# Sparse product in two layers: groups of 1536 sorted edges, a block of 128 table columns in one of four tiles of 32 places

### What does this kernel compute?

```python
N, D, B, L, NNZ, LAYERS = 12500, 128, 1024, 50, 200000, 2
def spmm(h):
    return jax.ops.segment_sum(adj_val[:, None] * h[adj_col], adj_row, num_segments=N)
h = acc = E                      # adj_row is sorted, adj_col is random
for _ in range(LAYERS):
    h = _l2norm(spmm(h))
    acc = acc + h
graph_item_embs = acc / (LAYERS + 1)
hidden = graph_item_embs[items]
seq_hidden = jnp.take_along_axis(hidden, alias_inputs[..., None], axis=1)
...                              # attention over L positions gives sess_emb
select = W_K * _l2norm(sess_emb)
scores = select @ _l2norm(graph_item_embs).T
```

### What does the change do?

A period is now six direct groups of 1024 edges and three sorted ones of 1536, 10,752 edges; there are 18 periods, and six direct groups stand alone ahead of the first. Each sorted group is sorted for itself: a block of 128 table columns gets one of four tiles of 32 places, and a chunk of 128 places takes four blocks, gathered by four matmuls at four positions of the array with one one-hot instead of two. That makes 25 chunks a group, 75 a period, in 21 units of three or four. Their sums go to 128 rows at a time, one bank for each sorted group, and each is added to the accumulator by itself. The sort ranks by a one-hot of 98 blocks, a 12 x 12 comparison within a partition and matmuls over all twelve columns. The loads of the edges and of the groups' first and last rows follow the new shape. Some VectorE additions and products are written as scalar_tensor_tensor. The fallback for groups that don't fit is rewritten for both group sizes.

```diff
-    DIRECT = 9
-    PART = 4
-    SPAN = DIRECT + PART
+    DIRECT = 6
+    PART = 3
+    BQ = 12
+    BE = P * BQ
+    SPAN = DIRECT * GE + PART * BE
+    PERIODS = NNZ // SPAN
+    ALONE = (NNZ - PERIODS * SPAN) // GE
...
-    CB = 2 * P
-    BLK = -(-N // CB)
-    RW = 288
+    TILE = 32
+    LANES = P // TILE
+    BLK = -(-N // P)
+    CH = -(-BLK // LANES)
+    CHUNKS = PART * CH
     CU = 4
-    TS = 32
-    UNITS = -(-BLK // CU)
+    PU = -(-CH // CU)
+    UNITS = PART * PU
...
 def block_rows
                 for c, b in enumerate(chunks(u)):
-                    for h in range(2):
-                        for s in range(0, P, TS):
-                            last = mm(brow_ps[s:s + TS, c * D:(c + 1) * D], oh[:, h, c * P + s:c * P + s + TS],
-                                      gnat_b[:, 2 * b + h, :], start=h == 0, stop=h == 1, tile_position=(0, s))
+                    for j in range(LANES):
+                        at = slice(j * TILE, (j + 1) * TILE)
+                        last = mm(brow_ps[at, c * D:(c + 1) * D], oh[:, c * P + j * TILE:c * P + (j + 1) * TILE],
+                                  gnat_b[:, min(b % CH * LANES + j, BLK - 1), :], start=True, stop=True,
+                                  tile_position=(0, j * TILE))
...
 def block_sums
-                    last = mm(bsum_ps, brows[:, u % 2, c * D:(c + 1) * D], bsel[:, u % 2, c, :],
-                              start=b == 0, stop=b == BLK - 1)
+                    last = mm(banks[PART_BANK[u // PU]], brows[:, u % 2, c * D:(c + 1) * D], bsel[:, u % 2, c, :],
+                              start=b % CH == 0, stop=b % CH == CH - 1)
...
 def sort_sums
                     for a in range(PART):
-                        mm(order_ps[:, a, :], before, order[:, a * Q + Q - 1, :], start=True, stop=a == 0)
-                        for x in range(a):
-                            last = mm(order_ps[:, a, :], every, order[:, x * Q + Q - 1, :], start=False, stop=x == a - 1)
+                        for r in range(BQ):
+                            last = mm(order_ps[:, a, :], before, block_hot[:, a * BQ + r, :], start=r == 0, stop=r == BQ - 1)
...
-                    for c in range(4):
-                        last = mm(slots_ps, slot_hot[:, e % 2, c, :], recs[:, e % 2, c, :],
-                                  start=e == 0 and c == 0, stop=e == EIGHTHS - 1 and c == 3)
+                    for c in range(PIECE):
+                        last = mm(slots_ps[:, a, :, :], slot_hot[:, e % 2, c, :], recs[:, e % 2, c, :, :],
+                                  start=part + c == 0, stop=part + c == BQ - 1)
...
 def distances, one_hots
-                for h in range(2):
-                    nc.scalar.activation(dist[:, h, 0:n], bcol_ps[:, 0:n], ACT.Abs, bias=minus_lane[:, h:h + 1]
-                                         ).then_inc(dist_done, 1)
+                nc.scalar.activation(dist[:, 0:n], bcol_ps[:, 0:n], ACT.Abs, bias=minus_lane).then_inc(dist_done, 1)
...
-                nc.scalar.activation(oh[:, :, 0:n], dist[:, :, 0:n], ACT.Relu, bias=plus_one[:, 0:1], scale=-1.0
+                nc.scalar.activation(oh[:, 0:n], dist[:, 0:n], ACT.Relu, bias=plus_one[:, 0:1], scale=-1.0
...
 pool
-                with pool.Fori(0, ITERS) as i:
+                with pool.Fori(0, NDIRECT // SETS) as i:
...
 vector, the sort of one group of a period (new)
+            def sort_hot(n, a):
+                es = slice(a * BQ, (a + 1) * BQ)
+                dve.wait_ge(sort_step, sort_at(n, 1))
+                v.tensor_tensor(block_hot[:, es, :], eblock_i[:, es].unsqueeze(2).broadcast_to([P, BQ, BLK]),
+                                iota[:, 0:BLK].unsqueeze(1).broadcast_to([P, BQ, BLK]), ALU.is_equal).then_inc(sort_step, 1)
...
+            def sort_ranks(n, a):
+                es = slice(a * BQ, (a + 1) * BQ)
+                dve.wait_ge(order_done, n + 1)
+                dve.wait_ge(sort_step, sort_at(n, S_CODES))
+                v.tensor_tensor(block_hot[:, es, :], block_hot[:, es, :],
+                                order_ps[:, a, :].unsqueeze(1).broadcast_to([P, BQ, BLK]), ALU.mult).then_inc(sort_step, 1)
+                dve.wait_ge(sort_step, sort_at(n, S_CODES + 2 * a + 1))
+                v.tensor_reduce(erank[:, es], block_hot[:, es, :], AX.X, ALU.add).then_inc(sort_step, 1)
```

More of the change, by code:

```diff
@@ L126, in session_graph_scores @@
         sel = take(SETS * Q * W).rearrange("p (s w) -> p s w", w=W)
[L127 to L132, removed]
+        rowrel = take(COLUMNS)
+        val = take(COLUMNS)
+        col = take(COLUMNS).bitcast(I32)
+        oh = take(CU * P)
+        iota = take(P)
+        dist = take(CU * P // 2).bitcast(F16)
         place_f = take(P)
@@ L146, in session_graph_scores @@
         lane = take(1)
-        minus_lane = take(2)
+        minus_lane = take(1)
         plus_one = take(1)
+        nwin_i, nwide_i = (take(NG, 1).bitcast(I32) for _ in range(2))
         take = carve(temps)
@@ L340, in chunks @@
         def chunks(u):
[L342 to L357, removed]
@@ L359, in session_graph_scores, with chunks_done, units_of, direct_group @@
-        S_ORDER, S_RANK, S_CODE, S_ALL = 15, 22, 53, 58
+            first, end = (CH * x // PU for x in (u % PU, u % PU + 1))
+            return range(u // PU * CH + first, u // PU * CH + end)
+        def chunks_done(layer, u):
+            return layer * PERIODS * CHUNKS + u // PU * CH + CH * (u % PU) // PU
+        def units_of(m):
+            return range(UNITS * m // DIRECT, UNITS * (m + 1) // DIRECT)
+        def direct_group(i, m):
+            return i * GP + (ALONE + m if m < DIRECT else ALONE + GP + m - DIRECT)
@@ new lines, in direct_col, with part_group, part_col, direct_use @@
+        def direct_col(i, m):
+            return i * QP + (ALONE * Q + (m * Q if m < DIRECT else QP + (m - DIRECT) * Q))
+        def part_group(i, k):
+            return i * GP + (ALONE + DIRECT + k)
+        def part_col(i, k):
+            return i * QP + ((ALONE + DIRECT) * Q + k * BQ)
+        def direct_use(layer, i, m):
+            j = (ALONE + m) % SETS
+            return i * STEPS + (used(layer, j) + (ALONE + m) // SETS)
+        LAST_PART, PART_0, PART_1 = 1, 4, 7
+        DIRECT_ADD = (2, 3, 5, 6, 8, ADDS)
@@ new lines, in session_graph_scores, with add_place, bank_free @@
+        DIRECT_BANK = (0, 1, 0, 3, 0, 2)
+        PART_BANK = (2, 1, 3)
+        def add_place(layer, i, place, first=False):
+            return i * ADDS + acc_at(layer, ALONE - 2 + place + (first and place == 0))
+        def bank_free(layer, i, m, first):
+            if first and m < 2:
+                return acc_at(layer, ALONE - 1 + m)
+            if m in (0, 1):
+                return add_place(layer, i, (DIRECT_ADD[4], PART_1)[m] - ADDS) + 1
+            return add_place(layer, i, (DIRECT_ADD[0], LAST_PART, DIRECT_ADD[2], PART_0)[m - 2], first) + 1
@@ L367, in session_graph_scores @@
-        SORT_SECOND = {"prepare": 2, "rank": 3, "eighths": {3: (0,), 4: (1, 2), 5: (3, 4), 6: (5, 6), 7: (7,)},
-                       "decode": 7, "place": 8}
+        SORT = {"columns": 0, "hot": (1, 2, 3), "order": 4, "pairs": 4, "codes": 5, "ranks": (6, 7, 8), "slots": 9,
+                "ninths": {10: (0, 1), 11: (2,), 12: (3, 4), 13: (5,), 14: (6, 7), 15: (8,)}, "decode": 17, "place": 18}
+        SORT_ALONE = {"columns": 0, "hot": (0, 0, 0), "order": 0, "pairs": 0, "codes": 0, "ranks": (1, 1, 1), "slots": 1,
+                      "ninths": {2: (0, 1, 2), 3: (3, 4, 5), 4: (6, 7, 8)}, "decode": 4, "place": 5}
@@ L452, in table_blocks @@
                              ).then_inc(s, 16)
[L454 to L465, removed]
+            head(adj_col, col, loaded["cols0"])
+            bounds(first_i, 0, loaded["first"])
+            head(adj_row, row_i, loaded["edges0"])
+            head(adj_val, val, loaded["edges0"])
+            for src, dst, k in ((adj_col, col, "cols0"), (adj_row, row_i, "edges0"), (adj_val, val, "edges0")):
+                edges(src, dst, 0, EARLY, loaded[k])
+            bounds(last_i, -1, loaded["last"])
             for x in range(PIECES):
@@ L558, in slow_gathers, with slow_group @@
             def slow_gathers(table):
+                def slow_group(g, c, columns):
+                    windows = pool.value_load(nwin_i[0:1, bass.ds(g, 1)], min_val=0, max_val=NB)
+                    with pool.If(windows > 0):
+                        m = pool.snap(slow_groups, min_val=0, max_val=2 * NG)
+                        pool.wait_ge(sl_group, m + 1)
+                        pool.sem_inc(pool_go, 1)
+                        nc.gpsimd.tensor_copy(idx_flat[:, 0:columns], col[:, bass.ds(c, columns)]).then_inc(sl_idx, 1)
+                        pool.wait_ge(sl_idx, m + 1)
+                        pool.sem_inc(pool_go, 1)
+                        for k in range(BQ):
+                            x = k % columns
+                            gather(gath[:, k, :], table, idx_flat[:, x:x + 1], sl_landed)
```

(132 more changed lines are left out.)

578 lines of the change are left out of this document (276 added, 302 removed).

### What did one profiled run look like?

One profiled execution on the slowest core, in us unless ns is written; L12 is line 12 of the kernel. 1 busy time (PEld: TensorE's weight loads), 2 busy tenths in 40 slices (PEclk: granted clock), 3 DMA queues, 4 the chain that ended last, 5 costly groups with the idle time before them and its releaser, 6 DMA issues.

```text
span 3324.8 us, 96080 instructions
## 1 busy us (share of the span) xinstructions
PE 2724.9 (82%) x35021; PEld 2224.6 (67%) x35022; DVE 1885.9 (57%) x5953; ACT 1416.1 (43%) x2927; POOL 2388.9 (72%) x2376
## 2 busy tenths in 40 slices
PE   4889888889888888985988888898888889925767
PEld 3777767667777667773877777777777777714434
DVE  7566656655666656643556556555566455425444
ACT  2444434434344333441545445444445445423444
POOL 7677777777777777775777777777777777647640
PEclk8999999999999999995999999989899999856778
DMA  9222222222222222224222222222222222259995
GB/s 148 48 53 57 52 53 56 54 54 58 53 53 57 57 51 58 55 56 130 55 64 73 64 73 66 70 63 70 61 73 70 63 72 72 57 72 93 140 152 190
DMA packets 221278, 242.13 MB, mean 73 GB/s; under 512 B 118062, under 2 KB 169352, under 8 KB 220776
## 3 DMA queue, kind: packets, MB, share of 16 engines
q0 software_dynamic: 78976, 168.25, 25.0%
q1 hardware_dynamic: 141800, 67.10, 7.4%
HBM read 190.32 MB, written 44.87 MB: 71 GB/s over the span
## 4 chain that ended last, share of the span: by engine, by line
POOL 62%; issue 22%; PE 9%; DMA 3%; DVE 2%; ACT 1%; POOLq 0%; DVEq 0%; SPq 0%; ACTq 0%
POOL arena L546 59%; POOL gnat L546 3%; PE win L647 2%; PE py L636 2%; DMA gnat<-gm_scratch,cidx 2%; DMA arena<-gm_scratch,cidx 1%; PE win L615 1%; PE pt L680 0%; PE py L820 0%; DMA arena<-h_scratch,idx_ring 0%; PE py L615 0%; DVE arena L1207 0%; ACT temps L948 0%; POOLq L583 0%; PE win L853 0%
## 5 line engine op out<-in xcount | busy, mean ns | idle before, releaser
L546 POOL DMA_INDIRECT arena<-in_L_rec_E,idx_ring x1084 | 1149.1, 1060 | 346.9 <-issue 328.1
L546 POOL DMA_INDIRECT arena<-h_scratch,idx_ring x1084 | 1047.7, 967 | 353.7 <-issue 328.2
L1229 DVE TENSOR_SCALAR stages<-arena,stages 128x288 f32<-128x288 f32 x1470 | 549.2, 435 | 790.3 <-PE win L647 780.5
L647 PE MATMUL win<-stages 128*128 128x288 f32 x2940 | 824.3, 423 | 0.0
L636 PE MATMUL py<-gnat,arena 128*32 128x128 f32 x23520 | 780.8, 288 | 4.0 <-ACT arena L928 4.0
L636 PEld LDWEIGHTS py<-gnat,arena 128*32 128x32 f32 x23520 | 665.0, 116 | 57.6 <-issue 12.7
L1207 DVE TENSOR_SCALAR arena<-arena 128x128 f32<-128x128 f32 x2176 | 592.2, 363 | 175.5 <-issue 113.4
L647 PEld LDWEIGHTS win<-stages 128*128 128x128 f32 x2940 | 532.2, 192 | 196.4 <-issue 71.2
L615 PE MATMUL win<-arena 128*128 128x128 f32 x2896 | 467.2, 311 | 202.6 <-issue 72.8
L615 PEld LDWEIGHTS win<-arena 128*128 128x128 f32 x2896 | 407.9, 216 | 254.6 <-issue 106.2
L914 ACT ACTIVATE arena<-pm,stages 128x512 f16<-128x512 f32 x780 | 474.6, 659 | 131.4 <-PE pm L625 124.3
(11 more groups left out here) (211 smaller groups left out, 1884.8 us busy)
## 6 DMA issues: line engine op xcount, KB each, us to landing
scores<-stages SPq DMA_DIRECT2D x24, 768.0 KB, 22.3
arena<-in_L_rec_E,idx_ring POOLq DMA_INDIRECT x1084
arena<-h_scratch,idx_ring POOLq DMA_INDIRECT x1084
gm_scratch<-temps SPq DMA_DIRECT2D x48, 256.0 KB, 2.5
h_scratch<-temps SPq DMA_DIRECT2D x24, 256.0 KB
small<-in_L_rec_E SPq DMA_DIRECT2D x24, 256.0 KB
scores<-arena SPq DMA_DIRECT2D x8, 768.0 KB, 4.7
arena<-gm_scratch,cidx POOLq DMA_INDIRECT x100, 15.4
```

The lines of the kernel that those rows point to most:

```text
L546: nc.gpsimd.indirect_dma_start(dst, None, src, bass.IndirectOffsetOnAxis(ap=index, axis=0)).then_inc(s, 16)
L647: last = mm(bsum_ps, brows[:, u % 2, c * D:(c + 1) * D], bsel[:, u % 2, c, :], start=b == 0, stop=b == BLK - 1)
L1229: v.tensor_scalar(bsel[:, u % 2, c, :], iota, brow[:, at], bval[:, at], ALU.is_equal, ALU.mult).then_inc(bsel_ready, 1)
```

### How long did it take before?

| what | value |
|---|---|
| median of 3 executions | 3306.37 us (3299.12 to 3307.23) |
| profiled execution, its own time | 3326.93 us |
| profiled span | 3324.8 us |
| TensorE busy | 2724.9 us (82%) |
| weight loads busy | 2224.6 us (67%) |
| GpSimd busy | 2388.9 us (72%) |
| VectorE busy | 1885.9 us (57%) |
| ScalarE busy | 1416.1 us (43%) |
| chain that ended last | GpSimd 62%, issue 22%, TensorE 9%, DMA 3% |
| gathers, line 546 | 1084 for each layer |

### Faster or slower?

The edit cost 2.0% of the run time.

The changed kernel takes 3374.0 us (3365.7 to 3386.9) where the kernel before, beside it, took 3306.8 us: a ratio of 1.020, 95% interval [1.016, 1.025]. The prediction was 3060 us.

The account below looks back on a forecast made before the run. GpSimd's gathers were taken as the limit, with TensorE close behind. Fewer gathers would free 449 us, but TensorE becomes the limit at some 95% busy, so half is kept, about 245: 3,060 us, between 2,960 and 3,190.

Parts of the forecast that it names:

- the 449 us: Both layers: 168 fewer gathers each would give back 232 + 217 = 449 us if GpSimd stayed the limit.
- The gathers: GpSimd's indirect gathers fall to 916 a layer, 1,264 and 1,184 us, and the limit passes to TensorE.
- TensorE's work: TensorE's work does not shrink with the gathers: about 1,300 us is kept in layer 0 and 1,220 in layer 1.
- column spreads: TensorE's column spreads go from 1,470 to 2,700, adding 131 us.
- direct sums: TensorE's sums of directly gathered rows lose 672 passes of 0.161 us, 108 us less.
- one-hot gathers: TensorE's one-hot gathers go from 23,520 to 21,600 passes, 64 us less.
- sums of chunks: On TensorE, 2,940 passes of 288 columns, 824 us, become 5,400 of 128 columns, 869 us: 45 us more.
- The sort's matmuls: Finer sorting adds an estimated 50 us in layer 0, taken from the same TensorE passes.
- at some 95% busy the layers take about 1,370 and 1,280 us: With TensorE as the limit, the layers take these times against 1,490 and 1,400 us; half of 449 us is kept.
- the flat 5%: The idle share left to TensorE in both layers by taking it as some 95% busy.
- the finer sort: Layer 0's finer sorting, put at 50 us more as an estimate from TensorE's passes.
- The way named for the other side: Every unit serialises its steps, about 4.1 us; 378 make 1,550 us a layer, kernel about 3,510 us; slower had chance 0.08.

### Why was the prediction wrong?

**The main cause.** The change takes 336 gathers off GpSimd, which had set the pace, but it makes the streams of the other engines longer by more than the slack they had. With every second gather left out, the kernel before takes 2989 us, where it takes 3296 us whole, and the changed one 3327 us: the kernel before had 307 us of slack behind its gathers, and the change added 338 us to what lies behind them. So nothing was left of the 449 us that the fewer gathers free on GpSimd. The 31 us over the slack and the 36 us that the changed kernel still pays to late gathers are the 2% that was lost.

**The gathers: right.** The forecast had them stop being the limit, and they did: GpSimd waits 494 us for ScalarE's index copies, that is for sets of buffers whose rows TensorE has not yet summed, where it waited 21 us before. Leaving out half of them in the changed kernel gives back only 1.1%.

**TensorE's work: near on the page, by luck.** The forecast summed the rows to about 54 us more work, for 2,780 us; the page shows 2730 us for 2725. Term by term the column spreads cost +134 us for a forecast +131, the direct sums -123 for -108. The one-hot gathers gave back nothing (780.4 us for 780.8) where 64 us were forecast, and the sums of chunks came out even (825 us for 824) where 45 us more were forecast. The sort's matmuls took 72 us more (214 us for 142) where 50 were forecast. (The times of such groups overlap, so they don't add up to the page's total.) But busy time of the kernel before was not its work: with half its gathers left out the same number of passes shows 2571 us instead of 2725. The likely reasons, which no run tells apart, are passes that run between late gathers and passes at the lower clock (the mean granted clock went from 0.90 to 0.92). Against 2571 the changed kernel, with half its gathers out too, has 2715: 144 us more.

A part of this is the fill of the chunks. A chunk of 128 places now holds 61 edges (4608 in 75) where it held 84 (4096 in 49), so a layer has 1350 chunks for 735. A chunk became cheaper on TensorE, 0.62 us for 1.06, but 615 more of them replace 168 direct columns at 0.22 us: 1350 x 0.62 + 916 x 0.22 = 1039 us a layer, against 735 x 1.06 + 1084 x 0.22 = 1018. That is 42 us in both layers, the sort is some 70 more, and the rest is put down to the lower clock without a run that shows it. Before any waiting is counted, this move had no TensorE time to win.

**The step that failed: "at some 95% busy the layers take about 1,370 and 1,280 us".** TensorE in the kernel before does reach 95% in a stretch of layer 1 once half the gathers are out of its way (763.5 of 800 us). In the changed kernel it reaches 84% there and 87% in layer 0, and a layer is 1549 and 1432 us. The forecast had no term for idle time but the flat 5%. With half the gathers out in both kernels, TensorE's idle time rose by 191 us (609 for 418): 40 us at the loop boundaries, 65 in waits for ScalarE's one-hots, 81 in waits for VectorE's, 18 for ScalarE's other work, less 40 in waits for VectorE's sort, and the rest in short gaps. The pieces:

- The loop boundary. At each period's end TensorE stands still for 3 to 4.6 us and VectorE for 3.7 to 5.4 us, and TensorE's next sums mostly run at the lower clock. The kernel before hides such gaps under its gathers: with two periods in one pass of the loop it takes the same time (ratio 1.001). The changed kernel has more boundaries and nothing over them: the same edit gives back 2.0%, about 67 us for 16 boundaries, 4.2 us each, which is as much as the whole loss.
- Small units. A unit is the three or four chunks whose rows are gathered and summed together. An old unit of four chunks held TensorE for 4.25 us, and the round through ScalarE lay hidden under it. A new one holds it for 2.0 to 2.3 us, about as long as gather, copy, one-hot and the next gather take one after the other, and there are 378 a layer for 195. So TensorE, with all gathers in place, waits for ScalarE's one-hots (68 us) and for VectorE's (82 us), where it waited 4 us for the first and not at all for the second.
- VectorE in layer 0. The forecast priced the finer sort for TensorE alone. VectorE's share rose from 64% to 74% of a stretch of layer 0; the sort cut by 5.3 us of VectorE's time a period gives 0.9% in the changed kernel. With half the sums of chunks left out on TensorE and ScalarE's unit steps on 128 columns, layer 0's periods hardly moved (81.9 us for 82.6), those of layer 1 fell from 73 to 64 us; with the sort cut on top layer 0's fell to 75 us. Layer 0 has two streams of nearly the same length, and lightening one shows the other. TensorE's waits for the sort itself did not grow: it waited 129 us for its steps before and waits 88 us now.
- The clock. A wait of 2.8 us or a boundary is mostly followed by passes at the lower clock. With half the gathers out in both kernels the granted clock of layer 1 is 0.93 where the kernel before, with waits only at the boundaries, has 0.97.

**The way named for the other side: wrong in its mechanism.** It had every unit serialise for 4.1 us, a price for which it named no row, and the kernel take 3,510 us. In the trace of the changed kernel units follow each other every 2.0 to 2.3 us; the time was lost beside them as above. Its chance, 0.08, was too small because the sum left the idle time of a denser, finer stream out.

Also in the time: the first gather starts 9.7 us later, behind eleven small loads of row bounds where there were two.

What stays open: how the 338 us divide exactly. The boundary (67 us for half of the inner ones) and the sort (about 30 us for half its width) were each measured by taking part of them away; the waits for the one-hots are read from the trace only. TensorE and ScalarE were only lightened together, which took 9 us off a period of layer 1, so their shares were not told apart. What makes the gap at the end of a loop pass is open too.

### What carries over to other kernels?

When work is moved off the engine that sets the pace, find the length of what is left before the move, by halving the limiting work in both kernels: busy shares behind a limit hide the fixed gaps, and contain waiting. Count what the new shape does to the number of units and to how full each is; a unit that has become shorter than the round through its helper no longer hides it. Gaps that were free under the old limit, such as the end of each loop pass, are on the path once it is gone, and may be the cheapest thing to remove.

### What did the runs show of the hardware that was not expected?

- TensorE's busy time for the same instructions depends on what it waits for. In the kernel before it is 2725 us with all gathers and 2571 us with half; the four-position gathers (23,520 passes in both) take 781 and 735 us.
- At the end of a pass of a long loop TensorE and VectorE stand still at once: in the changed kernel for 3.0 to 4.6 us and 3.7 to 5.4 us. In the kernel before it is 2.0 to 5.1 us on TensorE. GpSimd, in a loop of its own, runs on: in the kernel before none of its gaps between gathers that wait for nothing is over 0.4 us.
- Behind such a gap TensorE mostly runs at about half its speed for some microseconds: of the 30 boundaries inside the layers of the changed kernel, 3, all in layer 0, have a first sum of the usual length. In the changed kernel with half the gathers, layer 1:

```profile
1931.99 1.95 PE L703 MATMUL win<-arena 128*128 128x128 f32 x16
1933.78 0.33 PE L713 MATMUL pm<-bcol,stages 128*128 x3
...
1947.30 3.78 PE L703 MATMUL win<-arena 128*128 128x128 f32 x16 [4.28 <-issue]
1950.87 0.63 PE L713 MATMUL pm<-bcol,stages 128*128 x4
```

The 16 passes take 1.79 us at 2.4 GHz and 3.57 us at 1.2 GHz (to the start of the next group), 112 and 223 ns a pass. The Trainium skill, page "TensorE: Matmul & The Clock Gate", section "Wait — 56ns, not 53.3ns?", gives 55.6 and 106.7 ns from one matmul of 128 columns to the next at the two levels. The trace agrees with the factor of two between the levels; a float32 pass here takes twice the page's figure at each.
